# Four-layer attention and feed-forward decoder on eight cores: where a context load, key copies and a weight load are issued

### What does this kernel compute?

```python
# x (16, 56, 128), ctx_1024 (16, 1500, 128), mask (16, 1500)
x = x + L2_xattn(layernorm(x), ctx_1024, ...)   # 16 heads of 64
x = x + L2_ffn(layernorm(x), ...)
x = x + L3_xattn(layernorm(x), ctx_1024, mask, ...)   # 16 heads of 8
x = x + L3_ffn(layernorm(x), ...)               # 8 experts

# L2_xattn
q = (query @ Wq + bq).reshape(B, S, 16, 64); v = (value @ Wv + bv).reshape(B, 1500, 16, 64)
align = softmax(einsum('bqhd,bkhd->bhqk', q, v) / sqrt(64))
context = einsum('bhqk,bkhd->bqhd', align, v)   # then concat with query, @ Wfc + bfc, norm

# L3_xattn
q, k, v = q_input @ W_Q + b_Q, kv_input @ W_K + b_K, kv_input @ W_V + b_V
sim = where(mask, -big, einsum('bhqd,bhkd->bhqk', q, k) / sqrt(8))
out = einsum('bhqk,bhkd->bhqd', softmax(sim), v) @ W_O + b_O
```

### What does the change do?

The load of a batch's context is split in two functions. The second batch's turned context is loaded in `project_heads`, after the first's has been split; its plain context at the start of `attend`, ahead of the small feed-forward loads. The key copies go set by set instead of part by part; the mask copy follows the second set in the first batch and comes before all keys in the second. The output weights are loaded in `attend_sets` instead of `combine_heads`, so the wait for `cleared` on SyncE goes.

```diff
@@ -1338,11 +1338,13 @@
                              ).then_inc(b.keys_in[s], 16)
 
 
-    def load_context(self, sp, b, n):
-        one = bass.ds(n, 1)
-        sp.dma_start(b.cT[:, :], self.t["ctxT"][one].rearrange("a d k -> d (a k)")).then_inc(b.raw_in, 16)
-        sp.dma_start(b.c[:, :].rearrange("k (c d) -> k c d", d=D), self.t["ctx_1024"][one].rearrange(
-            "a (c k) d -> k (a c) d", k=CHUNK)).then_inc(b.raw_in, 16)
+    def load_turned_context(self, sp, b, n):
+        sp.dma_start(b.cT[:, :], self.t["ctxT"][n]).then_inc(b.raw_in, 16)
+
+
+    def load_values_context(self, sp, b, n):
+        sp.dma_start(b.c[:, :].rearrange("k (c d) -> k c d", d=D), self.t["ctx_1024"][n].rearrange(
+            "(c k) d -> k c d", k=CHUNK)).then_inc(b.raw_in, 16)
 
 
     def head_products(self, pe, b, left, right, g, banks):
@@ -1387,7 +1389,8 @@
 
             @block.sync
             def _(sp):
-                self.load_context(sp, l2, 0)
+                self.load_turned_context(sp, l2, 0)
+                self.load_values_context(sp, l2, 0)
 
             @block.gpsimd
             def _(g):
@@ -1744,6 +1747,11 @@
             tokens = lambda a: a.rearrange("p (b q) -> p b q", b=OWN)[:, :, 0:TOK]
             block = ctx.enter_context(nc.Block())
 
+            @block.sync
+            def _(sp):
+                sp.wait_ge(b.split, 2)
+                self.load_turned_context(sp, b, 1)
+
             @block.tensor
             def _(pe):
                 self.keep_busy(pe, 0, 9)
@@ -1799,7 +1807,6 @@
         self.stage = "l2att"
         QP, QH, QL, cT, c, cTh, cTl, cc, P = b.QP, b.QH, b.QL, b.cT, b.c, b.cTh, b.cTl, b.cc, b.P
         raw_in, high_in, split = b.raw_in, b.high_in, b.split
-        load_context = lambda sp, n: self.load_context(sp, b, n)
         ident, PS = self.ident, self.PS
         with ExitStack() as ctx:
             PT = self.sb(ctx, "PT", [CHUNK, CHUNKS, 4, 2, 128], F32R)
@@ -1839,14 +1846,9 @@
 
             @block.sync
             def _(sp):
+                sp.wait_ge(split, 4)
+                self.load_values_context(sp, b, 1)
                 self.load_units(sp)
-
-                def load(n, u):
-                    if 1 <= n < OWN:
-                        sp.wait_ge(split, 4 * n)
-                        load_context(sp, n)
-
-                run_steps(OWN, 2, 2, load)
                 self.load_experts(sp)
 
             @block.gpsimd
@@ -2073,10 +2075,6 @@
             @block.sync
             def _(sp):
                 self.load_sets(sp, s)
-                sp.wait_ge(s.cleared, 1)
-                for h in range(SETS):
-                    sp.dma_start(s.WOS[QUAD * h:QUAD * h + 8, :, :], t["L3_xattn_W_O"].rearrange(
-                        "(g h j) d -> h j g d", g=SETS, h=SETS)[h]).then_inc(s.wos_in, 16)
                 self.remap_keys(sp, s, 0)
 
             @block.gpsimd
@@ -2388,11 +2386,20 @@
 
 
     def remap_keys(self, sp, s, b):
-        for r, src, done in ((0, s.kh, s.kh_in), (1, s.kh, s.kh_in), (2, s.kl, s.kl_in)):
-            sp.wait_ge(done, BANKS * b + BANKS)
-            for g in range(SETS):
+        sp.wait_ge(s.kh_in, BANKS * b + BANKS)
+        for g in range(SETS):
+            for r in range(2):
                 sp.dma_start(s.KS[b][32 * r:32 * r + 32, g, :].bitcast(F32),
-                             src[32 * g:32 * g + 32, :].bitcast(F32)).then_inc(s.ks_in[b][g], 16)
+                             s.kh[32 * g:32 * g + 32, :].bitcast(F32)).then_inc(s.ks_in[b][g], 16)
+            if g == 0:
+                sp.wait_ge(s.kl_in, BANKS * b + BANKS)
+            sp.dma_start(s.KS[b][64:96, g, :].bitcast(F32),
+                         s.kl[32 * g:32 * g + 32, :].bitcast(F32)).then_inc(s.ks_in[b][g], 16)
+            if g == 1 and b == 0:
+                self.remap_mask(sp, s, b)
+
+
+    def remap_mask(self, sp, s, b):
         sp.wait_ge(s.maskb_in, 1)
         sp.dma_start(s.KS[b][96:97, :, :].bitcast(F32),
                      s.maskb[b:b + 1, :].bitcast(F32).unsqueeze(1).to_broadcast([1, SETS, KEYS])
@@ -2508,6 +2515,10 @@
 
             @block.sync
             def _(sp):
+                for h in range(SETS):
+                    sp.dma_start(WOS[QUAD * h:QUAD * h + 8, :, :], self.t["L3_xattn_W_O"].rearrange(
+                        "(g h j) d -> h j g d", g=SETS, h=SETS)[h]).then_inc(wos_in, 16)
+                self.remap_mask(sp, s3, 1)
                 self.remap_keys(sp, s3, 1)
                 sp.wait_ge(wos_in, 16 * SETS)
```

### Where does the old version spend its time?

One profiled execution on the slowest core, in us unless ns is written; L12 is line 12 of the kernel. 1 busy time (PEld: TensorE's weight loads), 2 busy tenths in 40 slices (PEclk: granted clock), 3 DMA queues, 4 the chain that ended last, 5 costly groups with the idle time before them and its releaser, 6 DMA issues. The chain is left out here.

```text
span 547.3 us, 10311 instructions; the slowest of 8 cores (540.5 to 547.3 us)
## 1 busy us (share of the span) xinstructions
PE 472.3 (86%) x4009; PEld 404.5 (74%) x4009; DVE 369.9 (68%) x902; ACT 258.0 (47%) x489; POOL 99.8 (18%) x132
## 2 busy tenths in 40 slices
PE   5988999995999789988897968769999869979885
PEld 4786889994888257777774957559999757657784
DVE  4358699982567888835667965668886547758346
ACT  2238778880312255531248913366555322525342
POOL 3034345310003000003104022045110224000010
PEclk9999999999899899999989999979999988979998
DMA  4032379999500279952030001492000370710000
GB/s 105 6 79 80 107 226 236 239 250 238 129 18 1 113 276 250 211 124 52 1 113 2 1 0 20 125 296 81 0 1 1 91 171 10 154 21 2 2 2 5
DMA packets 59887, 52.57 MB, mean 96 GB/s; under 512 B 8996, under 2 KB 53294, under 8 KB 59838
## 3 DMA queue, kind: packets, MB, share of 16 engines
q1 hardware_dynamic: 59306, 51.64, 38.1%
q10 hardware_dynamic: 532, 0.26, 0.2%
HBM read 47.04 MB, written 0.09 MB: 86 GB/s over the span
## 5 line engine op out<-in xcount | busy, mean ns | idle before, releaser
L115 PE MATMUL PS<-all_ident 128*128 128x128 f32 x722 | 97.1, 291 | 17.0 <-PEq L649 7.3
L115 PEld LDWEIGHTS PS<-all_ident 128*128 128x128 f32 x722 | 91.8, 205 | 19.3 <-issue 18.5
L887 DVE TENSOR_TENSOR l0f_hl<-l_P,l0f_hh 128x448 fp32r<-128x448 f32 x64 | 46.3, 772 | 6.5 <-ACT l0f_hh L830 5.8
L822 ACT ACTIVATE l_P<-PS,l_P 128x448 f32<-128x448 f32 x64 | 40.3, 640 | 13.1 <-PE PS L756 13.1
L2785 DVE TENSOR_REDUCE l3att_parts<-PS 112x1 f32<-112x500 f32 x48 | 30.3, 672 | 13.1 <-PE PS L2551 12.6
L1983 ACT CAST l2att_PT<-PS 125x512 fp32r<-125x512 f32 x42 | 21.9, 594 | 30.5 <-PE PS L1915 30.5
L830 ACT CAST l0f_hh<-l_P 128x448 fp32r<-128x448 f32 x64 | 34.6, 569 | 0.0
L2029 DVE TENSOR_TENSOR l2att_PT<-PS,l2att_PT 125x512 fp32r<-125x512 f32 x42 | 26.3, 682 | 8.9 <-ACT l2att_PT L1983 8.9
L2023 DVE TENSOR_REDUCE l2att_neg<-PS 128x1 f32<-128x1500 f32 x14 | 24.1, 1719 | 10.9 <-PE PS L1908 10.9
L1181 ACT ACTIVATE l_P<-l_P,l1c_small 128x500 f32<-128x500 f32 x24 | 16.8, 701 | 27.2 <-DVE l1c_small L1231 27.2
L771 PE MATMUL PS<-l0f_hh,l_cTs 128*128 128x448 f32 x64 | 24.1, 377 | 1.3 <-DVE l0f_hl L887 1.2
(11 more groups left out here) (599 smaller groups left out, 1184.0 us busy)
## 6 DMA issues: line engine op xcount, KB each, us to landing
all_stock<-in_ctxT SPq DMA_DIRECT2D x12, 750.0 KB, 7.7
l0f_w<-in_L_ffn_W SPq DMA_DIRECT2D x16, 256.0 KB, 4.2
all_stock<-in_L_ffn_w SPq DMA_DIRECT2D x16, 256.0 KB
l_spare<-in_ctx SPq DMA_DIRECT2D x6, 672.0 KB
l0f_GB<-l0f_gates SPq DMA_DIRECT2D x8, 448.0 KB, 7.2
l_cT<-in_ctxT SPq DMA_DIRECT2D x4, 750.0 KB, 7.4
l_W<-in_ctx SPq DMA_DIRECT2D x4, 672.0 KB
l_QC<-in_ctxT SPq DMA_DIRECT2D x2, 750.0 KB, 10.2
```

Source lines behind the costliest of these rows:

```text
L115: pe.matmul(self.PS[:, bank, 0:128], self.ident[:, :], self.ident[:, :], start=True, stop=True)
L822: act.activation(hf[i % RING], PS[:, c, 0:HALF_TOK], ACT.Gelu, bias=b1[:, e, c:c + 1]).then_inc(h_in, 1)
L887: v.tensor_tensor(hl[:, half, c, :], hf[i % RING], hh[:, half, c, :], ALU.subtract).then_inc(hl_in, 1)
```

### How fast was the old version?

| | |
|---|---|
| time, median of 3 runs | 551.11 us (549.52 to 553.47) |
| the profiled execution's own time | 549.13 us |
| its span on the slowest core (core 2) | 547.3 us |
| spans of the cores | 540.5 to 547.3 us |
| PE busy, share of the span | 472.3 us, 86% |
| DVE busy | 369.9 us, 68% |
| ACT busy | 258.0 us, 47% |
| POOL busy | 99.8 us, 18% |
| mean granted TensorE clock of the core | 0.963 |

### Faster or slower?

The kernel now needs 2.6% less time.

The changed kernel takes 536.86 us (median of 4 runs, 536.70 to 539.63) where the kernel before, on the same chip, took 552.20 us (549.52 to 553.47). The ratio is 0.9741, with a 95% interval of 0.9708 to 0.9775: about 14.3 us less (the medians alone differ by 15.3 us).

What follows compares the result with a forecast made beforehand. Three waits, each holding TensorE, were to give 7.0, 2.0 and 3.65 us: 12.7 us off 551.1, or 538.4; 0.6 added for the next limit made about 539.0 us, range 535.5 to 543.5.

Steps and rivals of the forecast that it cites:

- The context wait: Layer-2 attention, second batch's context: TensorE's 6.6 us idle and 1.4 us of clock come back, less 1.0: 7.0 us.
- That allowance: Layer-2 attention: 1.0 us taken off the gain for ScalarE's and GpSimd's splitting work that stays.
- The reason that I hinted at for its length: Layer-2 attention: the large expert loads follow at once behind the second batch's context transfers; no size given.
- The end of the combining block: Without output weights, SyncE waits for low keys, then about eleven issues of 0.69 us end near 447.1: 2.0 us gained.
- The gap before the second batch: Last attention: with mask ahead and set-by-set copies, first keys land before TensorE asks; its whole 3.65 us wait goes.
- The risk: TensorE, less idle, gets the low clock for longer; some 26 us would give all back, 552 us; little seen for it.
- the three waits: TensorE's waits for the second batch's context, at the combining block's end, and for the second batch's keys: 12.7 us together.
- a next limit on VectorE: VectorE, busy through most of these stretches, meets part of the gains as next limit: 0.6 us added to the time.

### Why was the prediction right, and where it was not?

The main cause of the measured 14.3 us is the place of the second batch's context loads in the layer-2 attention. Before, they stood behind sixteen small loads, some 11 us of issuing; from the second issue to the copy that waits for them they need 12.6 us on the core shown (11.8 to 13.3 by core), and ScalarE waited 5.8 to 7.7 us and TensorE, on that core, 6.6 us. With the context loads moved alone, the attention block fell from 90.35 to 82.1 us and the kernel by a ratio of 0.9872. The second cause is the order of the key copies and the mask in the last attention (eight groups, four for each batch): 5.75 us between group 3 and the end of group 7. With this order changed alone the kernel paid 1.7 us for it in the combining block, the block ahead of the last attention, and the changed kernel, whose output weights load later too, 0.35 us. The three parts measured alone multiply to 0.9872 x 0.9901 x 0.9965 = 0.9740, against 0.9741 for the whole. That close an agreement is chance, as each ratio is known to 0.3 or 0.5% only.

**The context wait, forecast at 7.0 us: right in kind, 8.15 measured.** The step was: TensorE's idle 6.6 us and 1.4 us of low clock come back, less 1.0 us for the splitting work of ScalarE and GpSimd. That allowance was the mis-sized term. ScalarE's copy of 1.47 us fell into idle time that it had before every tile: 2.03 us stood before the casts of the tile ahead, 0.69 us before those behind the copy. From exponential to exponential across the copy the changed kernel takes 5.09 us, as for the tile ahead.

**The reason that I hinted at for its length was wrong.** I wrote that the large expert loads follow at once. In the kernel before, core 2, a small load stands behind the context's, takes 8.66 us to issue, and the first of 512 KB is issued only at 353.46 us, 2.7 us before ScalarE's copy starts.

```profile
343.92 8.66 SPq L1723 DMA_DIRECT2D all_stock<-in_b1T  x1
...
353.46 0.33 SPq L1726 DMA_DIRECT2D all_stock<-in_L_ffn_b  x1
```

With the expert loads held back until the context had landed, the block still took 90.15 us and the landing 11.4 to 13.1 us by core. Nor was the load one block earlier needed: with both transfers at the head of the attention the block took 82.2 us.

**The end of the combining block, forecast at -2.0 us: failed; the block did not shrink (+0.35 us).** The step was: without the issues of the output weights (3.89 us) SyncE has only to wait for the low keys, and then issues eleven more transfers at 0.69 us each, 7.6 us. The low keys came as forecast: they were written by about 433.5 us and their first copy was issued at 433.72. The step that failed is "as about eleven issues of 0.69 us follow": in the changed kernel, core 6, the eleven ran from 433.72 to 443.83 us, 10.1 us or 0.92 each, and TensorE waited 4.5 us at the block's end.

Most of this is the order of the copies. With the order alone changed, the last eleven issues took 9.5 to 9.8 us by core against 7.7 to 7.9 before, and the block grew by 1.7 us. Nor were the 3.89 us the weights' own. With the weights alone moved into the next block, their four issues took 1.9 us there, while the first two key copies, now in the weights' place, took 3.0 us instead of 1.2; all twelve took 11.0 us instead of 8.2, and the block became 0.6 us shorter, not 2. Full DMA engines explain neither. With the order alone changed they were as full as before (a share of 0.99 against 1.00), and the first slow copy was issued at a share of 0.11. Why an issue is slower in this place and in this order stays open.

**The gap before the second batch, forecast at -3.65 us: right, 3.8 measured.** The step was: with the mask ahead and the copies set by set, the first set's keys land before TensorE asks. It held: no wait stands before group 4 in the changed kernel. Mask and order share the gain: the mask ahead alone took 2.15 us of it. The twelve copies are 2.25 MB. In the kernel before, core 2, they kept the DMA engines nearly full through three windows of 4 us, so the place of a copy in the queue decides when it lands:

```profile
469.00:473.00 4.00, 3.94 (x111) 2.98 (x111) 2.84 (x7) 2.38 (x3) 0.56 (x1) 1.00 0.93 210
473.00:477.00 4.00, 3.52 (x89) 2.94 (x92) 3.33 (x7) 2.21 (x3) 0.00 (x0) 1.00 1.02 205
477.00:481.00 4.00, 1.35 (x49) 1.07 (x34) 0.67 (x4) 1.58 (x3) 0.00 (x0) 1.00 0.84 174
```

By the Trainium skill (DMA: Bandwidth & Descriptors, "Queues, rings and completion order"), each DMA engine consumes the descriptors of a queue in order, though completion is not guaranteed to follow the order of issue. The order of landing seen here agrees with the first half: of the four copies that group 4 needs, the trace names the one issued last, the low keys' copy, once the mask stood first (1.56 us of waiting on one core). In the kernel before, the mask was issued last of all.

**Not in the sum: 1.95 us of clock behind that gap.** I counted the low clock behind the context wait, and not behind the gap before group 4. In the kernel before, the first four microseconds from group 4 had a granted clock of 0.50, which is the 1.2 GHz level, on five cores and 0.60 or 0.61 on three. Core 1:

```profile
481.10:485.10 4.00, 4.00 (x14) 2.93 (x14) 2.91 (x5) 0.40 (x1) 0.00 (x0) 0.50 0.00 0
```

In the changed kernel the same stretch ran at 1.00 on all eight cores. On core 1 the first two score products took 0.61 us, against 1.15 before:

```profile
463.50:467.50 4.00, 3.77 (x78) 2.44 (x79) 3.54 (x7) 2.58 (x2) 0.00 (x0) 1.00 0.52 108
```

Groups 4 to 7 fell from 21.75 to 19.8 us with that, on all eight cores. By the Trainium skill (TensorE: Matmul & The Clock Gate, Part 1), the array's clock has just two states, and it is recent activity that opens the gate to the full one. The runs agree: 0.50 to 0.61 behind the gap of 6.2 us, 1.00 behind that of 2.4. With the mask alone moved (a gap of 4.05 us) it was 1.00 on four cores, where groups 4 to 7 took 19.9 us, and 0.66 to 0.69 on the other four, where they took 20.9 to 22.3 us for the same work.

**The risk did not come.** It was that less idle time might bring the low clock for longer stretches and give all back. The mean granted clock rose instead, from 0.965 and 0.964 on the two dies to 0.978 and 0.970.

Of the three waits one was forecast 1.15 us too small, one gave nothing where 2.0 us were forecast, and one was right. A clock term of 1.95 us was missing, and the 0.6 us taken off for a next limit on VectorE has no run that shows it. Together the stages give 13.85 us where the forecast had 12.1. That the range of 535.5 to 543.5 held the 536.86 us is in part luck: what did not come at the combining block was made up by what had not been counted.

### What carries over to other kernels?

Put a large load that an engine will wait for ahead of the small ones that nobody waits for yet: sixteen small issues in front of it cost some 11 us here and 8.2 us of the kernel, and a load one block earlier still added nothing. An issue's duration in the timeline is no constant and need not belong to the load that is issued: the four weight loads took 3.89 us in one place and 1.9 in another, and in the first place two key copies became as slow as two of the weight loads had been. So do not count all of a load's issuing as gained when the load goes. When a wait of TensorE goes, add the slow matrix products behind it to the gain, at every such wait, and not only at the largest.

### What did the runs show of the hardware?

Most issues on SyncE's queue took 0.3 to 0.7 us in the stretches shown. Slower ones came in two places. A load issued right behind the context's transfers took 6.75 us in the changed kernel, 8.58 with both parts at the head of the attention, and 8.66 for a bias of 16 KB in the kernel before. And the first two issues behind the small copies of ones in the combining block took 2.9 to 3.4 us together on every core of every kernel looked at, whether they were weight loads or key copies. A window of 4 us over the weight loads had a DMA share of 0.12, one of 1.8 us over the first key copy 0.11.

The context's two transfers, 1.5 MB, took 11.8 to 13.3 us by core from the second issue until the copy behind them with the expert loads behind, and 11.4 to 13.1 us without, there at a DMA share of 0.36 to 0.53 (core 3). The key copies within the core ran at shares of 0.84 to 1.02 and 174 to 210 GB/s (core 2). Why the context's transfers leave half of the engines idle stays open; no run here varied them.
